# Expert rows gathered at most twelve tiles ahead of their transposes, in a ring of 24 places

**Profiler page.** How to read it: one execution, slowest core, us unless ns; L and a number is a source line. 1 busy time by engine, 2 the same in 40 slices (tenths; PEclk the granted TensorE clock), 3 DMA queues, 4 the chain that set the end, 5 groups by cost and what they waited for, 6 DMA issues and landing times.

```text
span 751.3 us, 19912 instructions
## 1 busy us (share of the span) xinstructions
PE 543.2 (72%) x6240; PEld 492.2 (66%) x6242; DVE 364.9 (49%) x1325; ACT 356.8 (47%) x1079; POOL 281.9 (38%) x308
## 2 busy tenths in 40 slices
PE   4989889973127268777778996770895876799984
PEld 4958788952114158776667886770795865788952
DVE  5646599979993035524445651110133333343226
ACT  6433367756563035433445774330562443455623
POOL 3000000003616731454665445567225555545520
PEclk9999899996556679988999999686898789999997
DMA  8950000041013235333444654442365554456744
GB/s 230 252 230 3 2 2 0 0 177 48 1 70 115 82 88 147 92 116 110 131 115 141 211 152 134 114 126 71 102 201 173 181 178 122 139 150 189 218 164 137
DMA packets 55746, 92.28 MB, mean 123 GB/s; under 512 B 10352, under 2 KB 26096, under 8 KB 55152
## 3 DMA queue, kind: packets, MB, share of 16 engines
q1 hardware_dynamic: 45424, 72.35, 31.8%
q0 software_dynamic: 10240, 18.89, 8.4%
HBM read 78.07 MB, written 17.37 MB: 127 GB/s over the span
## 4 chain that ended last, share of the span: by engine, by line
PE 40%; DVE 16%; issue 14%; another core or an unknown queue 13%; ACT 7%; POOL 6%; DVEq 2%; DMA 2%; POOLq 0%; SPq 0%; ACTq 0%
PE bank L2144 14%; PE bank L2137 11%; POOL yd L596 5%; ACT value L879 3%; DVE shared L1183 2%; DVE shared L1175 2%; DVE early L1463 2%; DMA shared<-yd 1%; PE bank L1731 1%; PE bank L1836 1%; PE bank L1768 1%; PE bank L2129 1%; PE bank L1758 1%; PE bank L1999 1%
## 5 line engine op out<-in xcount | busy, mean ns | idle before, releaser
L879 ACT ACTIVATE value<-bank,shared 128x128 f32<-128x128 f32 x632 | 180.8, 373 | 252.3 <-remote 132.5
L2144 PE MATMUL bank<-shared,value 128*128 x1264 | 188.9, 297 | 98.5 <-ACT value L879 75.8
L2144 PEld LDWEIGHTS bank<-shared,value 128*128 128x128 f32 x1264 | 169.1, 208 | 109.5 <-issue 108.8
L596 POOL DMA_INDIRECT yd<-early x128 | 130.3, 1018 | 165.1 <-DVE early L1659 145.5
L2137 PE MATMUL bank<-early,shared 128*128 x1264 | 183.0, 290 | 7.7 <-issue 5.0
L2137 PEld LDWEIGHTS bank<-early,shared 128*128 128x128 f32 x1264 | 166.2, 205 | 8.5 <-issue 7.9
L1659 DVE SCALAR_TENSOR_TENSOR early<-bank,value,early 128x128 f32 x158 | 55.4, 351 | 231.2 <-PE bank L2144 110.1
L588 POOL DMA_INDIRECT shared<-xd,early x128 | 124.2, 970 | 86.4 <-issue 49.6
L559 POOL TENSOR_TENSOR shared<-shared,xn 128x512 f32<-128x512 f32 x4 | 5.1, 1267 | 174.4 <-DVE xn L1258 166.6
L2129 PE MATMUL bank<-ident,shared 128*128 128x128 f32 x128 | 36.3, 287 | 20.6 <-issue 15.7
L887 ACT ACTIVATE early<-bank 128x128 f32<-128x128 f32 x128 | 37.9, 299 | 7.7 <-remote 6.8
(11 more groups left out here) (334 smaller groups left out, 693.6 us busy)
## 6 DMA issues: line engine op xcount, KB each, us to landing
shared<-w1b SPq DMA_DIRECT2D x158, 258.0 KB
w1b<-in_w_t SPq DMA_DIRECT2D x1, 4096.0 KB, 17.4
shared<-col_dram SPq DMA_DIRECT2D x1, 4096.0 KB, 13.3
shared<-in_w_t SPq DMA_DIRECT2D x1, 4096.0 KB, 12.4
att<-yd SPq DMA_DIRECT2D x8, 512.0 KB
shared<-yd SPq DMA_DIRECT2D x4, 1024.0 KB, 9.5
xd<-xnT SPq DMA_DIRECT2D x2, 1280.0 KB
shared<-xd,early POOLq DMA_INDIRECT x128
```

Source lines behind the costliest of these rows:

```text
L596: pool.indirect_dma_start(out=yd[:, :], out_offset=bass.IndirectOffsetOnAxis(ap=idx_dst[:, m:m + 1], axis=0), in_=yg[:, m % SLOTS, :], in_ ...
L879: ins = act.activation(hT[:, i % 2, tok(c)], bank[2 + i % 2][:, tok(c)], ACT.Gelu, bias=w1_now[:, i % WR, F + c:F + c + 1])
L2144: ins = mm(bank[6 + i % 2][:, 0:D], hT[:, i % 2, tok(c)], w2_sb[:, bass.ds(e, 1), c, :] .rearrange("p a d -> p (a d)"), start=(c == 0), st ...
```

**Starting point.**

- time, median of 3 runs: 759.54 us (754.55 to 760.06)
- profiled execution, its own time and span: 753.02 us, 751.3 us
- mean granted TensorE clock: 0.872
- PE, PEld busy: 543.2 us (72%), 492.2 us (66%)
- DVE, ACT, POOL busy: 364.9 us (49%), 356.8 us (47%), 281.9 us (38%)
- 128 gathers on Pool (L588): 124.2 us, 970 ns each
- 128 scatters on Pool (L596): 130.3 us, 1018 ns each
- 158 loads of first weights: 258.0 KB each
- chain that ended last: PE 40%, DVE 16%, issue 14%, another core or an unknown queue 13%

**Reference program.**

```python
x = x + layernorm(attention(layernorm(x), edges, weights))
x = x + layernorm(moe(layernorm(x), keys, w1, b1, w2, b2, rw, rb))

def moe(x, keys, w1, b1, w2, b2, rw, rb):
    diff = x[:, :, None, :] - keys
    logits = -sum(diff * diff, -1) + einsum('bld,ed->ble', x, rw) + rb
    topv, topi = top_k(logits, 4)
    w = softmax(topv)
    hidden = gelu(einsum('bld,efd->blef', x, w1) + b1)      # 16 experts, F = 512
    exp_out = einsum('blef,edf->bled', hidden, w2) + b2
    return sum(w[..., None] * take(exp_out, topi), 2)
```

**Change tried.** A gather gets one more wait: that of tile n (from the 13th on) waits until TensorE has done n - 11 transposes, so at most twelve tiles are gathered and not yet transposed. The ring keeps its 24 places, and the other waits stay.

```diff
     BEHIND = 36
     GRP = 4
     XR = 24
+    PACE = 12
     XSEM = 12
     WR = 4
     BEHIND_2 = 13
@@
             def rows(n):
+                if n >= PACE:
+                    pool.wait_ge(xgT_ps, n - PACE + 1)
                 if n >= XR:
                     pool.wait_ge(own_ready, 3 * ((n - XR) // GRP) + 1)
                 if n >= XSEM:
```

**Effect.**

| | before | after |
|---|---|---|
| time, median, of the comparison | 757.04 us (752.26 to 760.06) | 716.27 us (714.01 to 719.15) |
| profiled span | 751.3 us | 713.0 us |
| mean granted TensorE clock | 0.872 | 0.898 |

The account below looks back on a forecast made before the run. Where the change acts, it took steps to be bound by arrival of their first weights, not TensorE. Sum: 759.5 - 15.5 (second burst) - 16 (first burst) + 3 (scatter catch-up) = 731 us, range 714 to 753.

Parts of the forecast that it names:

- The bursts as the place of the gain: Cutting both runs of back-to-back gathers, at the start and near 500 us, saves 16 us and 15.5 us.
- The 15.5: Second burst: 27 us with 3 steps becomes 11.5 us, as about six gathers go at once instead of 19.
- the 16: First burst's saving in us: longer by 9 gathers than the other, but begun with weights still to come.
- one indirect DMA to a step hides: Where Pool issues about one scatter a step, steps take 2.0 us; moved gathers ride on steps of about 2.3 us.
- First weights as what the steps wait for: In the bursts, steps are bound by arrival of first weights, not TensorE; the chain's 14.77 us wait is weight loads.
- The stretch with a gather and a scatter: As many steps as before carry both, left at 3.6 us each; catching up on later scatters costs perhaps 3 us.
- The rival that spreading gains nothing: Each gather delays weights about 1 us anywhere; with later scatters, about 772 us; slower by over 1% given 0.06.
- The rival's other half: Later scatters free the ring of 32 results too late for VectorE: half a microsecond on some 25 steps.

**Why the time fell, and where the prediction was right and wrong.**

**The main cause.** Before the change Pool issued 28 gathers at 229 us and, in the second half, 19 at 501 us (with a scatter just ahead), one behind the other with 0.3 us between. While such a run lasted, the other engines saw late what TensorE had finished: in the second run ScalarE stood idle for 21.2 us before a gelu, and the signal that it waited for came 20.3 us after the recorded end of the products. VectorE and the weight loads waited behind it, and 3 steps passed in 27 us. Held to twelve tiles ahead, the runs are 16 and 11 DMAs long. From there to the next scatter the gathers leave one by one behind a transpose, but for four in a row at 255 us and two at 487 us. That saved 14.8 us at the first run and 17.2 us at the second, 32.0 us where the two profiled spans differ by 38.3 us. That the close row of gathers is what costs, and not their number, their order or their lead, was shown by two small fills on Pool behind each gather in place of the limit: 717.0 us against 749.7 us for the kernel before beside it, ratio 0.961 (0.954 to 0.968). In that kernel both bursts were gone, and a wait of 20.58 us came up where Pool, behind with its scatters, issued 23 DMAs in a row. With a limit of eighteen tiles instead of twelve the runs were 22 and 16 DMAs long, and the two places took 9.1 and 9.0 us more than with twelve.

**The bursts as the place of the gain: right.** The prediction put 16 us and 15.5 us on cutting the two bursts, and 14.8 and 17.2 us were measured. The 15.5 was worked out from steps per stretch; the 16 was only set beside it, so its closeness is in part luck. More gathers went in a row than forecast (16 where it had about 14, and 8 where it had six). Its means were right as well: one indirect DMA to a step hides. It counted 2.3 us for a step with one gather, and 2.3 and 2.4 us were measured.

**First weights as what the steps wait for: wrong.** The prediction took the 14.77 us that the chain of waits stands in the burst for the arrival of the weights. They end at 526.58 us, where the increment of TensorE's semaphore for products recorded as done at 506.25 us is recorded. From 509 to 526 us not one packet of the queue of weight loads moved, and the 16 DMA engines were 23% busy: the loads had not been issued, since each waits for a gelu, and the gelu for TensorE's signal. With the loads cut to an eighth of their bytes the kernel took 747.9 us, ratio 0.9998 (0.9957 to 1.0039). The size of the gain came out because it was taken from steps per stretch, which hold whatever the wait is for: a right size from a wrong cause.

On sharing between queues the Trainium skill, "DMA: Bandwidth & Descriptors", section "Queues, rings and completion order", says that each DMA engine goes round the queue rows that have work, a packet at a time. By that rule a weight load, once issued, would have moved between gathers. The trace of before doesn't test it: from 509 to 526 us it shows no weight packet, as none was waiting.

**The stretch with a gather and a scatter: wrong in size.** The prediction left it at 3.6 us a step and added 3 us for scatters that start about four steps later. They start two steps later (behind 18 of VectorE's adds, 16 before). In the first half steps 16 to 48 got 7.9 us shorter, and a step with both went from 96 / 27 = 3.6 us to 3.1 us; in the second half steps 84 to 157 took 183.5 us before and after. With 1.9 us in steps 0 to 16, and with the 3 us that were added and did not come, this is the larger part of the miss: 731 us was forecast, 716.3 us measured, inside the range of 714 to 753. The kernel before was also 2.5 us faster in the comparison (757.04 us) than the 759.5 us the sum starts from. That pauses let TensorE's signals through here too is read from the trace alone: behind four DMAs Pool now stops about 1.4 us for the next transpose, while before it ran six in a row behind a late result. In four such pauses on end, from 314 to 335 us, TensorE's increments for first products are recorded 1.05 to 1.16 us after the last DMA ended, in two of them as a pair 0.22 us apart. No run separates the pauses from the later start of the scatters.

**The rival that spreading gains nothing: fell.** At a cost of 1 us for every gather wherever it runs, the kernel with the fills and no limit would have taken as long as the one before; it took 33 us less. The rival's other half, later scatters that hold up VectorE, would have shown as longer steps where gather and scatter go together, and those got shorter. With eighteen tiles ahead the time was 732.1 us, ratio 0.980 (0.973 to 0.987), between no limit and twelve, as a cost by the length of the run has it.

**Left open.** The runs don't tell what in an indirect DMA of Pool holds TensorE's signals back, why single ones come through in mid-run, whether the pause counts or the rate (a gather every 1.7 to 2.0 us with the fills, every 1.25 us without), nor whether the signal alone is late or some products too. For this last the records point both ways: six signals that close four groups of eight products and two transposes came within 0.35 us, which points to held signals, and in the first run of the kernel before one first product started 1.84 us after the end of the one ahead of it.

**What to carry to other kernels.**

A prefetch that runs as far ahead as its ring allows can cost more than it hides: pace it by its consumer, or put small work between, so that Pool doesn't issue indirect DMAs in long unbroken rows beside TensorE work that others wait for. When the chain shows a wait for an unknown queue, look at whether that queue moved anything in the stretch, and who had yet to ask it, before the wait is put down to bandwidth. When work is moved, look for the run that forms later; the kernel with the fills lost part of its gain to a row of 23 DMAs that it had made itself.

**What the runs showed of the hardware.**

Beside a row of Pool's indirect DMAs (0.95 us each, 0.3 us between), an engine that waited for TensorE's products started 20.35 us after the recorded end of these products, with the DMA engines 23% busy. The same came up with the weight loads at an eighth of their bytes (20.85 us of waiting) and with gathers and scatters mixed (20.58 us). ScalarE's signals were not late beside such a row: a transpose started 0.14 us after the end of the copy that it waits for. With gathers one by one, 19 in 40 us, it did not: steps ran at 2.3 us, and TensorE's increments were recorded 0.01 to 0.02 us after its products. TensorE's granted clock went with it: 0.63 in the second burst before, where TensorE mostly stood idle, and 0.89 in the stretch with one gather a step after, between levels of 1.2 and 2.4 GHz.
